# Normalised attention: scores of four heads as row tiles from their stack, exponentials over three banks

### What does this kernel compute?

```python
# normalised attention: 16 heads of width dk = 8, 2048 tokens
Qn = Q / jnp.maximum(jnp.linalg.norm(Q, axis=-1, keepdims=True), EPS)
Kn = K / jnp.maximum(jnp.linalg.norm(K, axis=-1, keepdims=True), EPS)
scores = jnp.einsum('bhqd,bhkd->bhqk', Qn, Kn) / jnp.sqrt(jnp.float32(dk))
attn = jax.nn.softmax(scores, axis=-1)
head_outs = jnp.einsum('bhqk,bhkd->bhqd', attn, V)
...
# causal linear attention, one step for each token
S = S + kt[..., :, None] * vt[..., None, :]
z = z + kt
num = jnp.einsum('bhi,bhij->bhj', qt, S)
den = jnp.sum(qt * z, axis=-1, keepdims=True)
```

### Which lines change?

The scores of a head use only its 32 rows of `KQ`, as stationary and as moving operand, so `Qz` and the copies into it are gone; the three tiles of a unit lie in three different row groups and go to three banks. An exponential covers three banks, and the probabilities lie in a ring of 12 tiles. The order of score tiles runs through all chunks and groups in one unrolled list; the value products follow two units behind. The values of all 16 heads are padded once, into `vall`. In the causal stage the scores are row tiles too, ordered so that neighbours lie in different row groups and banks, and TensorE's loop there is unrolled.

```diff
+CW = 3
+CRING = 4 * CW
+CTILES = HG * NC * NT * HG
+CUNITS = -(-CTILES // CW)
...
-        Qz = BIG[:, H * T:2 * H * T].rearrange("p (h t) -> p h t", h=H)
+        cprobs = big_words(64, CRING, CT)
+        vall = big_words(88, NT, H, 32)
...
-            def spread_queries(n):
-                sp.wait_ge(qz_clear, 1)
-                with sp.Fori(0, NC) as c:
-                    sp.wait_ge(kq_ready, c * 4 + (16 * n + 4))
-                    for j in range(HG):
-                        rows = slice(32 * j, 32 * j + 32)
-                        sp.dma_start(Qz[rows, j:H:HG, bass.ds(c * CT, CT)],
-                                     KQ[rows, :, 0, bass.ds(c * CT, CT)]).then_inc(qz_ready, 16)
...
-            pool.memset(Qz.bitcast(F32), 0.0).then_inc(qz_clear, 1)
-            def group_values(n):
-                pool.memset(osb, 1.0).then_inc(os_clear, 1)
-                pool.memset(vgrp, 0.0).then_inc(os_clear, 1)
-                pool.wait_ge(os_clear, 2 * n + 2)
-                with pool.Fori(0, HG) as g:
-                    pool.wait_ge(pv_done, g * (NC * NT) + (HG * NC * NT * n + 2))
-                    pool.tensor_copy(vgrp[:, :, :, 0:VW], vaug[:, :, bass.ds(g * HG, HG), :]).then_inc(vgrp_ready, 1)
-            pool.wait_ge(v_ready, NC)
-            group_values(0)
+            pool.memset(vall, 0.0).then_inc(vall_clear, 1)
+            pool.wait_ge(vall_clear, 1)
+            for c in range(NC):
+                here = slice(c * TPC, (c + 1) * TPC)
+                pool.wait_ge(v_ready, c + 1)
+                if c == 0:
+                    pool.memset(osb, 1.0).then_inc(os_clear, 1)
+                pool.tensor_copy(vall[:, here, :, 0:VW], vaug[:, here, :, :]).then_inc(vall_ready, 1)
...
-            def attend(n, keys, queries):
-                U = 2 * NT
-                def scores(g, qc, i, u):
-                    pe.wait_ge(exp_done, i * U + (U * HG * NC * n + u + (0 if u >= 3 else (1, 1, -1)[u])))
-                    for j in range(2):
-                        head = 2 * (u % 2) + j
-                        mm = pe.matmul(ps[2 * (u % 3) + j], keys(g, head, u // 2), queries(g, head, qc), start=True, stop=True)
-                    mm.then_inc(scores_ready, 1)
-                def chunk(g, qc, more):
-                    i = g * NC + qc
-                    for kt in range(NT):
-                        if kt < NT - 2:
-                            ahead = (2 * kt + 3, 2 * kt + 4)
-                        elif kt == NT - 2:
-                            ahead = (2 * kt + 3,)
-                        else:
-                            ahead = ()
-                        for u in ahead:
-                            scores(g, qc, i, u)
-                        if kt == NT - 1 and more:
-                            for u in range(3):
-                                scores(g, qc + 1, i + 1, u)
-                        pe.wait_ge(exp_done, i * U + (U * HG * NC * n + 2 * kt + 2 + 2))
-                        if kt == 0:
-                            pe.wait_ge(os_ready, i + (HG * NC * n + 1))
-                            pe.wait_ge(vgrp_ready, g + (HG * n + 1))
-                        for j in range(HG):
-                            mm = pe.matmul(ps[6][32 * j:32 * j + 32, :], vgrp[:, kt, j, :], probs[:, kt % 2, j, :],
-                                           start=(kt == 0), stop=(kt == NT - 1))
-                        mm.then_inc(pv_done, 1)
+            def cos_tile(m):
+                i, kt, j = m // (NT * HG), m // HG % NT, m % HG
+                return i // NC, i % NC, kt, j
+            def cos_scores(u):
+                if u >= 2:
+                    pe.wait_ge(exp_done, u - 1)
+                for m in range(CW * u, min(CW * u + CW, CTILES)):
+                    g, qc, kt, j = cos_tile(m)
+                    rows = slice(32 * j, 32 * j + 32)
+                    mm = pe.matmul(ps[m % (2 * CW)], KQ[rows, g, 1, kt * P:(kt + 1) * P], KQ[rows, g, 0, qc * CT:(qc + 1) * CT],
+                                   start=True, stop=True)
+                mm.then_inc(scores_ready, 1)
+            def cos_values(i, kt):
+                g = i // NC
+                pe.wait_ge(exp_done, (HG * (i * NT + kt) + HG - 1) // CW + 1)
+                if i == 0:
+                    pe.wait_ge(vall_ready, kt // TPC + 1)
+                if kt == 0:
+                    pe.wait_ge(os_ready, i + 1)
+                for j in range(HG):
+                    mm = pe.matmul(ps[6][32 * j:32 * j + 32, :], vall[:, kt, g * HG + j, :],
+                                   cprobs[:, (HG * (i * NT + kt) + j) % CRING, :], start=(kt == 0), stop=(kt == NT - 1))
+                mm.then_inc(pv_done, 1)
+            def cos_turned(b):
+                return pe.transpose(ps[7][:, b * P:(b + 1) * P], osb[:, b * P:(b + 1) * P], ident[:, :])
+            def cos_attend():
+                nxt = 0
+                for u in range(CUNITS + 2):
+                    if u < CUNITS:
+                        cos_scores(u)
+                    while nxt < HG * NC * NT and (HG * nxt + HG - 1) // CW <= u - 2:
+                        i, kt = nxt // NT, nxt % NT
+                        cos_values(i, kt)
                         if kt in (2, 3, 4, 5):
-                            b = kt - 2
-                            if b == 0:
-                                pe.wait_ge(oT_taken, i + ((HG * NC + 1) * n + 1))
-                            mm = pe.transpose(ps[7][:, b * P:(b + 1) * P], osb[:, b * P:(b + 1) * P], ident[:, :])
-                            if b == 3:
+                            if kt == 2:
+                                pe.wait_ge(oT_taken, i + 1)
+                            mm = cos_turned(kt - 2)
+                            if kt == 5:
                                 mm.then_inc(oT_psum, 1)
-                with pe.Fori(0, HG) as g:
-                    for u in range(3):
-                        scores(g, 0, g * NC, u)
-                    with pe.Fori(0, NC - 1) as qc:
-                        chunk(g, qc, True)
-                    chunk(g, NC - 1, False)
-                pe.wait_ge(os_ready, HG * NC * (n + 1) + 1)
-                pe.wait_ge(oT_taken, (HG * NC + 1) * n + HG * NC + 1)
+                        nxt += 1
...
-            pe.wait_ge(qz_ready, 16 * HG * NC)
-            pe.wait_ge(os_clear, 2)
-            attend(0, lambda g, j, kt: KQ[:, bass.ds(g, 1), 1, kt * P:(kt + 1) * P].rearrange("p a t -> p (a t)"),
-                   lambda g, j, qc: Qz[:, bass.ds(g * HG + j, 1), bass.ds(qc * CT, CT)].rearrange("p a t -> p (a t)"))
+            pe.wait_ge(os_clear, 1)
+            cos_attend()
...
-            pe.wait_ge(qz_ready, 2 * 16 * HG * NC)
             def tile_scores(t):
-                here = bass.ds(t * P, P)
+                here = slice(t * P, (t + 1) * P)
                 pe.wait_ge(amask_ready, t + 1)
-                for h in range(H):
-                    g, j = h // HG, h % HG
-                    mm = pe.matmul(ps[g][:, j * P:(j + 1) * P], KQ[:, g, 1, here], Qz[:, h, here], start=True, stop=True)
+                for g in range(HG):
+                    for j in range(HG):
+                        rows = slice(32 * j, 32 * j + 32)
+                        mm = pe.matmul(ps[j][:, g * P:(g + 1) * P], KQ[rows, g, 1, here], KQ[rows, g, 0, here], start=True, stop=True)
                 mm.then_inc(cs_psum, 1)
...
-                        mm = pe.matmul(ps[7][32 * j:32 * j + 32, cols], v_pad[:, b, h, :], amask[:, b, h, :],
+                        mm = pe.matmul(ps[7][32 * j:32 * j + 32, cols], v_pad[:, b, h, :], amask[:, b, j * HG + g, :],
...
-            with pe.Fori(0, NT // 2 - 1) as i:
-                for b in range(2):
-                    tile_scores(i * 2 + (b + 1))
-                    tile_out(i * 2 + b, b)
-            tile_scores(NT - 1)
-            tile_out(NT - 2, 0)
-            tile_out(NT - 1, 1)
+            for t in range(NT):
+                if t + 1 < NT:
+                    tile_scores(t + 1)
+                tile_out(t, t % 2)
...
-            def attend(n, scale):
-                with act.Fori(0, HG) as g:
-                    for qc in range(NC):
-                        i = g * NC + qc
-                        for kt in range(NT):
-                            act.wait_ge(pv_done, i * NT + (NT * HG * NC * n + kt + 1))
-                            for half in range(2):
-                                u = 2 * kt + half
-                                act.wait_ge(scores_ready, i * (2 * NT) + (2 * NT * HG * NC * n + u + 1))
-                                act.activation(probs[:, kt % 2, 2 * half:2 * half + 2, :],
-                                               banks[:, 2 * (u % 3):2 * (u % 3) + 2, :], ACT.Exp, scale=scale).then_inc(exp_done, 1)
-            act.sem_inc(exp_done, 2)
+            def cos_attend():
+                for u in range(CUNITS):
+                    m, w = CW * u, min(CW, CTILES - CW * u)
+                    if m >= CRING:
```

(31 more changed lines are left out.)

### What did one profiled run look like?

How to read it: one execution, slowest core, us unless ns; L and a number is a source line. 1 busy time by engine, 2 the same in 40 slices (tenths; PEclk the granted TensorE clock), 3 DMA queues, 4 the chain that set the end, 5 groups by cost and what they waited for, 6 DMA issues and landing times.

```text
span 2325.9 us, 35195 instructions
## 1 busy us (share of the span) xinstructions
PE 1969.6 (85%) x12898; PEld 880.9 (38%) x12898; DVE 1341.3 (58%) x2827; ACT 1377.3 (59%) x1502; POOL 42.2 (2%) x82
## 2 busy tenths in 40 slices
PE   3788669999999978589387667999999999999478
PEld 2576422222222236456355442333333333332356
DVE  5547620000000046446687778888888888882688
ACT  0004469999999953311265553666666666668256
POOL 3000000000000000011000000000000000000000
PEclk8769789999999989789589888999999999999589
DMA  1000000000000000100100000000000000000100
GB/s 48 0 1 14 18 18 0 0 0 0 0 0 0 0 5 1 27 10 0 36 1 5 1 0 1 1 1 1 1 1 1 1 1 1 1 1 1 36 1 18
DMA packets 15098, 14.77 MB, mean 6 GB/s; under 512 B 2496, under 2 KB 13088, under 8 KB 15008
## 3 DMA queue, kind: packets, MB, share of 16 engines
q1 hardware_dynamic: 15008, 13.56, 2.3%
HBM read 8.25 MB, written 1.05 MB: 4 GB/s over the span
## 4 chain that ended last, share of the span: by engine, by line
PE 66%; DVE 13%; ACT 11%; issue 9%; DMA 1%; ACTq 0%; DVEq 0%; SPq 0%
PE banks L1096 11%; PE banks L1050 10%; PE banks L1077 9%; ACT probs L1213 6%; PE banks L693 6%; PE banks L670 5%; PE banks L985 3%; PE banks L969 2%; PE banks L642 2%; DVE BIG L1767 2%; PE banks L814 1%; PE banks L593 1%; DVE W4K L1939 1%; PE banks L1023 1%; PE banks L886 1%
## 5 line engine op out<-in xcount | busy, mean ns | idle before, releaser
L1321 ACT ACTIVATE probs<-banks 128x1024 f32<-128x1024 f32 x512 | 496.3, 1021 | 265.0 <-PE banks L1077 264.5
L1923 DVE TENSOR_REDUCE W4K<-banks 128x1 f32<-128x512 f32 x944 | 590.2, 684 | 80.3 <-PE banks L1050 76.5
L1213 ACT ACTIVATE probs<-banks 128x1024 f32<-128x1024 f32 x512 | 495.4, 1021 | 31.6 <-PE banks L693 16.3
L1050 PE MATMUL banks<-BIG 128*128 128x512 f16 x1024 | 350.1, 391 | 15.4 <-DVE W4K L1939 12.7
L1077 PE MATMUL banks<-BIG 128*128 128x512 f16 x1024 | 304.3, 380 | 4.0 <-DVE W4K L1948 2.5
L670 PE MATMUL banks<-BIG 128*128 x1024 | 269.2, 383 | 8.9 <-DMA BIG<-BIG 5.0
L693 PE MATMUL banks<-probs,W4K 128*32 128x512 f32 x2048 | 272.8, 605 | 2.4 <-ACT probs L1213 2.4
L1096 PE MATMUL banks<-probs,W4K 128*32 128x512 f32 x2048 | 272.7, 605 | 0.4 <-ACT probs L1321 0.4
L1050 PEld LDWEIGHTS banks<-BIG 128*128 128x128 f16 x1024 | 80.6, 99 | 297.1 <-DVE W4K L1923 210.8
L1608 DVE COPY W4K<-banks 128x512 f32<-128x512 f32 x16 | 11.1, 692 | 303.2 <-PE banks L693 303.2
L670 PEld LDWEIGHTS banks<-BIG 128*128 x1024 | 88.6, 101 | 233.0 <-ACT probs L1213 134.2
(11 more groups left out here) (314 smaller groups left out, 2074.0 us busy)
## 6 DMA issues: line engine op xcount, KB each, us to landing
BIG<-BIG SPq DMA_DIRECT2D x32, 128.0 KB, 2.4
BIG<-in_m_w SPq DMA_DIRECT2D x2, 1024.0 KB, 5.9
BIG<-W4K SPq DMA_DIRECT2D x64, 1.0 KB
out<-X SPq DMA_DIRECT2D x1, 1024.0 KB, 5.1
a_proj<-in_a_proj SPq DMA_DIRECT2D x16, 1.0 KB
BIG<-in_f_B SPq DMA_DIRECT2D x1, 256.0 KB, 2.9
BIG<-in_f_A SPq DMA_DIRECT2D x1, 256.0 KB, 3.1
a_proj<-in_r_wr SPq DMA_DIRECT2D x1, 256.0 KB, 2.6
```

Source lines behind the costliest of these rows:

```text
L1050: return pe.matmul(bank, RQ[:, head, tile * P:(tile + 1) * P], RK[:, head, c * CT:(c + 1) * CT], start=True, stop=True)
L1213: act.activation(probs[:, kt % 2, 2 * half:2 * half + 2, :], banks[:, 2 * (u % 3):2 * (u % 3) + 2, :], ACT.Exp, scale=scale).then_inc(exp_ ...
L1321: act.activation(probs[:, kt % 2, 2 * half:2 * half + 2, :], banks[:, 2 * half:2 * half + 2, :], ACT.Exp, scale=1.0 / (S_ROT * S_ROT * (DH ...
L1923: dve.tensor_reduce(mxp[:, n // MCH % 2, n % MCH:n % MCH + 1], bank, AX, ALU.max).then_inc(ring_taken, 1)
```

### What were the times without the change?

| | |
|---|---|
| time, median of 3 runs | 2328.76 us (2328.5 to 2329.07) |
| profiled execution, its own time | 2328.24 us, span 2325.9 us |
| busy over the span | PE 85%, ACT 59%, DVE 58% |
| exponentials of the normalised attention, first and last start | 319.4 and 840.5 us |
| 640 to 760 us (inside that stage) | PE busy 118.24, ACT 113.34 of 120 us, granted TensorE clock 1.00 |
| 880 to 1000 us | PE busy 74.15, ACT 40.37 of 120 us, clock 0.78 |
| 1020 to 1100 us (causal stage) | PE busy 77.30, DVE 47.06 of 80 us, clock 1.00 |

### Did it help?

Faster: a run takes 4.1% less time than it did.

The changed kernel takes 2233.56 us (median of 4 runs, 2230.48 to 2236.72) against 2328.63 us for the kernel before: ratio 0.9594, 95% interval 0.9575 to 0.9612. The four executions of the changed kernel fall into two pairs, 2230.5 and 2230.7 us at a mean granted clock of 0.910 and 2236.4 and 2236.7 at 0.907, and the profiled one is of the second pair, so that the spans differ by less than the medians (95.1 us).

The account below looks back on a forecast made before the run. The prediction took ScalarE's exponentials to bound the attention stage and, after the change, VectorE to limit the causal stage. Savings of 37 + 7 + 13 = 57 us gave 2272 us, between 2252 and 2302 us.

Parts of the forecast that it names:

- attention stage, 522.2 to 462.0: Normalised attention stage: from about 522 us to about 485 us, 37 us less.
- up to the first exponential: Start of the attention stage, 5 us late behind the copies that spread the queries; without them 4 us saved.
- between the two stages, second copies: Second use of the copies that spread the queries; without them 3 us saved.
- causal stage, first to last masking: Causal stage: overlapping row tiles make VectorE the limit; about 0.8 us saved in each of 16 tiles, 13 us.
- ScalarE sets the pace. Its 512 exponentials of two banks follow one another at 0.98 us: Attention stage: ScalarE limits, 502 us of exponentials in about 522, while TensorE mostly waits for them.
- some 20 us of the stage go where a chunk or a head group begins anew: Attention stage: restarts at new query chunks or head groups cost some 20 us; the unrolled stream should save most.
- the third bank carries the gain: Attention stage: 342 three-bank exponentials of about 1.41 us, 0.42 of it for the added bank, make 481 us.
- three row tiles may overlap: Attention stage scores: TensorE's 269 us stay if row tiles gain nothing, perhaps 100 us if three overlap.
- The strongest way to a slower kernel: Attention stage: no row-tile overlap, TensorE granted 0.9, products take 602 us, kernel near 2390 us; chance of slower 0.08.

### Why was the prediction wrong?

It forecast the right sign and a gain of 57 us, to 2272 us with a range down to 2252; the kernel gained 95 us and takes 2233.6. The main cause of the gain: TensorE, with its score products on all 128 rows, paced the attention stage before, and with overlapping row tiles it no longer does. Row tiles alone, put into the kernel before, brought it from 2328.1 to 2282.6 us and its stage from 522.2 to 478.0; the changed kernel with full-row products took 2289.0 us in place of 2233.6, its stage 516.8 in place of 462.0.

The terms, from the traces of the two profiled executions, whose spans differ by 91.5 us:

| term | predicted us | measured us |
|---|---|---|
| attention stage, 522.2 to 462.0 | 37 | 60.2 |
| up to the first exponential (319.4 to 308.3): copies that spread the queries, clearing at the start | 4 + 0 | 11.1 |
| between the two stages, second copies (159.8 to 153.9) | 3 | 5.9 |
| causal stage, first to last masking (83.9 to 66.2) | 13 | 17.7 |
| behind the causal stage | 0 | -3.4 |
| sum | 57 | 91.5 |

**The step that failed: "ScalarE sets the pace. Its 512 exponentials of two banks follow one another at 0.98 us".** They did, but as a mean of two values. Three short stretches of ScalarE's timeline in the kernel before, each beginning with the exponential then running:

```profile
640.11 1.94 ACT L1213 ACTIVATE probs<-banks 128x1024 f32<-128x1024 f32 x2
...
641.03 2.07 ACT L1213 ACTIVATE probs<-banks 128x1024 f32<-128x1024 f32 x2
...
642.08 1.94 ACT L1213 ACTIVATE probs<-banks 128x1024 f32<-128x1024 f32 x2
```

The starts lie 0.92 and 1.05 us apart. The longer distance stands before the first exponential of a key tile, the one that in the code waits for the value products of two key tiles earlier, since their probabilities lie where it writes. TensorE in the same stretch:

```profile
639.90 1.04 PE L670 MATMUL banks<-BIG 128*128 x4
...
640.87 1.07 PE L693 MATMUL banks<-probs,W4K 128*32 128x512 f32 x8
...
641.87 1.04 PE L670 MATMUL banks<-BIG 128*128 x4
...
642.83 1.07 PE L693 MATMUL banks<-probs,W4K 128*32 128x512 f32 x8
...
643.83 0.39 PE L670 MATMUL banks<-BIG 128*128 x1
```

Four scores and a set of value products follow one another without a gap, 1.965 us for a key tile, where ScalarE needs 2 x 0.92 = 1.84; a set of value products ends at 641.94 us, and the held exponential starts at 642.08. The prediction had the numbers: it added the busy times to 273 + 269 = 542 us in a stage of 522 and still took TensorE to be waiting. The page did not settle it, since its waits show weight loads idle until an exponential is done, which happens on both sides of a tight ring; the starts show which side had room, and the two runs named above, one with row tiles alone and one with all but them, settle it. So the stage was TensorE's: freeing it took 44 us off by itself, where the forecast had nothing for it.

**That some 20 us of the stage go where a chunk or a head group begins anew** was half right. Between two key tiles TensorE at times turns a part of the finished chunk:

```profile
560.01 1.94 ACT L1213 ACTIVATE probs<-banks 128x1024 f32<-128x1024 f32 x2 [0.18 <-PE banks L693]
...
561.91 0.33 PE L701 MATMUL banks<-ident,W4K 128*128 128x128 f32 x1
...
562.08 1.03 PE L670 MATMUL banks<-BIG 128*128 x4
562.13 1.94 ACT L1213 ACTIVATE probs<-banks 128x1024 f32<-128x1024 f32 x2 [0.18 <-PE banks L693]
```

That key tile takes 2.12 us in place of 1.965, and ScalarE waits for the value products behind it. At the 64 places with such a product the starts lie 1.20 us apart in place of 1.05, 9.8 us in all; the new groups and chunks make another 9 (three distances of 2.71 us and 12 of 1.37). So half of the 20 us, too, was TensorE's work and no restart.

So an exponential's third bank of 0.42 us was added to a base of 0.98 that already held waiting, and about 1.41 us came out (0.98 + 0.42 is 1.40; 342 of them are 480 us where 481 stands). The estimate of the bank itself was near: where nothing holds them, starts lie 0.92 us apart for 1024 elements before (0.904 with two-bank exponentials in the changed kernel) and 1.33 for 1536 in the changed kernel, the commonest distance there. 342 x 1.33 = 455 us, and 7 us of waits are left in the stage's 462. The Trainium skill, page "ScalarE: Activation LUTs", section "What ACT_TABLE_LOAD costs", gives 186 ns + 0.833 ns an element for an ACTIVATE with immediate scale and bias and an overlap of about 93 ns back to back; by it an estimate for 1536 elements is 1.37 us. The trace's 1.33 is 3% lower.

**That the third bank carries the gain** fell with it. With two-bank exponentials put back into the changed kernel the stage took 470.5 us in place of 462.0 and the kernel 2242.4 us. Of the stage's 60.2 us the row tiles bring 44.2 when they come first; the score stream that runs ahead, the longer ring of probabilities and the values padded once 7.5; the third bank 8.5. Without row tiles, all the others together, the unrolled loops among them, bring 5.4.

**That three row tiles may overlap** was right, and a little hopeful: it put the scores at perhaps 100 us of TensorE, and they keep it busy for 134.3 in place of 269.2. The three matmuls of a unit, the scores of one exponential, stand in the trace as one stretch of 0.39 us, where three full-row products stood as 0.82 in the run with them. The Trainium skill, "TensorE: Matmul & The Clock Gate", section "Part 3: Packing small matmuls — row/col tiling", says that tiles in different row groups start about 4 ns apart and overlap; the starts here, 602.475, 602.479 and 602.482 us, agree.

**The causal stage** was forecast to lose 0.8 us for each tile of tokens, since VectorE would then limit it. The row tiles overlap there as forecast: a score product takes 27 ns of TensorE in place of 109, 0.43 us for a tile where 0.6 was guessed. But VectorE does not limit: TensorE is busy 62.79 of 67.80 us and VectorE 52.04, the chain of work that ended last is TensorE's but for about a tenth, and 1.1 us of each tile came off.

**The clearing** was missed. GpSimd no longer zeroes 16384 words a partition at the start but 8192, 6.92 us in place of 13.75, and VectorE's first layer-norm operations end with it: a TENSOR_SCALAR on 16 elements took 9.61 us before and 2.91 after. With the long clearing put back it took 9.30 us and the first transposes started 6.8 us later; 4.9 us of that were left at the first exponential and 4.8 in the span. Of the table's 11.1 us the clearing is then some 4.9 and the copies 6.2; by the first transposes it would be 6.8 and 4.3, and with one run only the sum is sure.

**The strongest way to a slower kernel**, that the row tiles do not overlap and that TensorE, idling in short gaps, is granted 0.9 of its clock, did not come. The tiles overlap, and the mean granted clock of the stage was 0.99 with TensorE busy 395 of 462 us. Inside the stage the clock did fall to its lower level once, for 3.4 us (514.0 to 517.4), and in the kernel before with row tiles alone twice, for 3.4 us each (at 440.4 and 679.3). In the two kernels with full-row products, where TensorE had next to no gaps, it did not, nor in the one with two-bank exponentials, where TensorE was busy 445 of 470.5 us.

The 3.4 us lost behind the causal stage come with the same busy times and a lower granted clock: that part took 1240.6 us at 0.922 before and 1244.0 at 0.919 after, but 1240.7 at 0.922 in the changed kernel with two-bank exponentials, whose code there is the same. So that code does not cost them; why one execution is granted less there stays open.

### What carries over to other kernels?

Read the pace of an engine from the distance between the starts of successive instructions, and look for two values in turn: the shorter is near its own, the longer holds a wait. When the busy times of an engine add up to about the length of a stage, as TensorE's 516 of 522 us here, suspect it first even if another one looks back to back as well, and ask what the ring costs with each of the two freed. Here, putting small products that use a quarter of the rows into different row groups brought 44 us of the stage alone, and everything widened around them 5 us without it.

### What did the runs show of the hardware that was not expected?

The recorded duration of an exponential grows while its pace does not: in the changed kernel the mean is 1592 ns with 342 of them in 462 us (1.35 us each), and with two banks 1601 ns at 0.919 us each, where the same two-bank instruction showed 1021 ns before. What a duration has beyond the distance of starts overlaps with the next instruction and can't be added up.

A GpSimd clearing held a VectorE operation of 16 elements until it ended (9.61 us beside a clearing of 13.75, 2.91 beside one of 6.92), while TENSOR_TENSOR operations of the same size just ahead ran in 0.18 to 0.19 us under the same clearing. The Trainium skill, "SBUF — State Buffer", section "SBUF: two separate sides", says that the two engines take a shared port pair exclusively, VectorE only for some forms of operation; the trace agrees.
